# Second normalisation and router logits per batch inside the attention, and an unrolled expert stage whose first tiles start there

### What does this kernel compute?

```python
# x: 8 batches x 256 tokens x 256, fp32; attention: 16 query heads, 4 key/value heads, D = 128
h = layernorm(x) * (1 + ca) + sa                # modulation rows per batch, from silu(c) @ wmod
q, k, v = h @ wq, h @ wk, h @ wv                # q, k rotated, divided by their norm, scaled
p = softmax(mask(tanh(q @ k.T * scale / 50) * 50))      # window |i - j| <= 128
x = x + ga * ((p @ v) @ wo)
h = layernorm(x) * (1 + cb) + sb                # the second normalisation
w = router(h @ Wr)                              # sigmoid, zone, exp, top 2 fallback: 8 weights a token
gate, up = h @ Wg[e], h @ Wu[e]                 # e = 0..7, F = 256; experts 0, 1 also + (h @ Ga) @ Gb
out = sum_e w[e] * ((silu(gate) * up) @ Wd[e])
x = x + gb * out
```

### Which lines change?

The normalisation statistics, rows, transposes, modulation and logits of batch b are now done in slots 4, 5 and 6 of batch b+1 (`second`), on the shared `ps_turn` banks and in the `xn` buffer; those of batch 7 come in the expert stage. The experts are reordered so that the two with low-rank parts are third and fourth. The 32 tiles of the expert stage run in the order of `TILES`: the first three token groups of experts 0 and 1, then the last group of both, then all others, unrolled with no loops. Eight half steps of gate and up and six of down go into slots 59 to 65 (`SLOT_UP`, `SLOT_DOWN`), with the splits of `h2` and of the first two experts and the routing of the first 1,536 tokens; the other 512 tokens are routed in tiles 5 and 6. For the first 14 half steps silu is made of Tanh (ScalarE) and one more VectorE operation. The first expert of each token group writes `acc` instead of adding to it, and the memset of `acc` is gone. Buffers of the new work lie in attention buffers that are free by then, so the expert stage uses the PSUM banks of the attention. The gate rows are loaded batch by batch.

```diff
-ORDER = (NL, *range(NL), *range(NL + 1, NE))
+ORDER = (NL, NL + 1, *range(NL), *range(NL + 2, NE))
+LOW = {e: n for e, n in enumerate(ORDER) if n < NL}
...
+LATE = NT // 4 - 1
+TILES = [(e, n) for e in range(2) for n in range(LATE)] + [(0, LATE), (1, LATE)] + [(e, n) for e in range(2, NE) for n in range(NT // 4)]
+FIRST_OF = {e: min(m for m, tile in enumerate(TILES) if tile[0] == e) for e in range(NE)}
+LAST_OF = {e: max(m for m, tile in enumerate(TILES) if tile[0] == e) for e in range(NE)}
+
+SLOT_UP = {59: [0], 60: [1], 61: [2], 62: [3], 63: [4], 64: [5, 6], 65: [7]}
+SLOT_DOWN = {61: [0], 62: [1], 63: [2], 64: [3], 65: [4, 5]}
+NEXT = 4
+SMOOTH = 14
+SLOT_H2 = {56: [0], 57: [1], 59: [2, 4], 60: [3, 5], 63: [6]}
+SLOT_EXPERT = {57: [(0, 0)], 58: [(0, 1)], 60: [(0, 2)], 62: [(1, 0), (1, 1)], 63: [(1, 2)]}
+SLOT_ROUTE = {59: [0], 60: [1, 2]}
+
+LATE_ROUTE = {NEXT + 1: [0], NEXT + 2: [1, 2]}
+LOW_STEPS = {NEXT + 1: [0], NEXT + 2: [1, 2], NEXT + 4: [3], NEXT + 5: [4, 5]}
+EXPERT_STEPS = {FIRST_OF[e] - 1 if e == 2 else FIRST_OF[e] - 2: [e] for e in range(2, NE)}
+TOKENS = (slice(0, 4 * LATE), slice(4 * LATE, NT))
+STEPS = 28
+BATCH_OF_H2 = [b for s in sorted(SLOT_H2) for b in SLOT_H2[s]] + [B - 1]
+SHARED = 60
+
+
 def rot_of(p):
 
     return ROT.index(PROJ[p])
...
+def second(s, place):
+
+    b, i = divmod(s, SLOTS)
+    return b - 1 if i == place and 1 <= b < B else None
...
+        here = [("o", s - 2)] if live(s - 2) else []
+        here += [("h", s // SLOTS + 1)] if turns_h(s) else []
+        here += [("r", b, r) for b, r in turns_of(s)]
+        here += [("h2", second(s, 5))] if second(s, 5) is not None else []
+        here += [("l", second(s, 6))] if second(s, 6) is not None else []
+        for key in here:
+            order.append((key, 0 if s > SHARED else (order[-1][1] + 1) % 2))
+    return order + [(("h2", B - 1), 0), (("l", B - 1), 0)]
...
+def up_pair(g):
+
+    return 0 if g < 2 * LATE else (g + 1) % 2
+
+
+def down_bank(d):
+
+    return 0 if d < 4 else d % 2
...
+        h2_hi = [place(f"h2_hi{n}", [P, KT, 2 * S], F32R, w_at + n * BLOCK) for n in range(4)]
+        h2_lo = [place(f"h2_lo{n}", [P, KT, 2 * S], F32R, w_at + (CHUNKS + n) * BLOCK) for n in range(4)]
+        acc = [place(f"acc{n}", [P, 4, E], F32, offset) for n, offset in enumerate((hf_at, qT_at, qT_at + 4 * 4 * E, k_at[1]))]
...
+        ps_g = [ps_proj[:, 0, :], ps_s[:, 0, :]]
+        ps_u = [ps_proj[:, 1, :], ps_s[:, 1, :]]
+        ps_d = [ps_turn[:, 1, :], ps_o[:]]
...
+            expert(0)
+            for b in range(2, B):
+                sp.wait_ge(y_gated, b - 1)
+                gate(b)
+            sp.wait_ge(h2_split, 1 + max(BATCH_OF_H2.index(b) for b in (4, 5)))
+            expert(1)
+            sp.wait_ge(we_split, 3)
+            expert(2)
...
+            def turn_h2(b):
+                bank = bank_of(("h2", b))
+                bank_free(TURN[("h2", b)], bank)
+                pe.wait_ge(ln2_done, TT * b + TT)
+                for k in range(KT):
+                    for t in range(TT):
+                        mm = pe.transpose(ps_turn[:, bank, k * S + t * P:k * S + (t + 1) * P], xn[:, t, k * P:(k + 1) * P], ident[:])
+                mm.then_inc(h2_turned, 1)
+
+            def router_logits(b):
+                bank = bank_of(("l", b))
+                bank_free(TURN[("l", b)], bank)
+                pe.wait_ge(h2_mod, 2 * b + 2)
+                pe.wait_ge(small_in, 48)
+                for t in range(TT):
+                    for k in range(KT):
+                        mm = pe.matmul(ps_turn[:, bank, t * NE:(t + 1) * NE], h2f[b][:, k, t * P:(t + 1) * P], wr[:, k, :],
+                                       start=(t == 0 and k == 0), stop=(k == KT - 1), skip_group_check=True)
+                mm.then_inc(logits_ready, 1)
+
+            def up(g):
+                m, f = divmod(g, 2)
+                e, n = TILES[m]
+                if m == FIRST_OF[e]:
+                    pe.wait_ge(we_split, 3 * e + 2)
+                if e == 0:
+                    pe.wait_ge(h2_split, 1 + max(BATCH_OF_H2.index(b) for b in (2 * n, 2 * n + 1)))
+                pair = up_pair(g)
+                if (was := last_with(up_pair, g)) is not None:
+                    pe.wait_ge(mid_done, was + 1)
+                elif pair == 0:
+                    pe.wait_ge(rotated, NR * B)
+                else:
+                    pe.wait_ge(exp_done, ALL)
+                for dst, w0 in ((ps_g[pair], 0), (ps_u[pair], 2)):
+                    for k in range(KT):
+                        mm = three(dst, we_hi[e % 2][:, w0 + k, f * P:(f + 1) * P], we_lo[e % 2][:, w0 + k, f * P:(f + 1) * P],
+                                   h2_hi[n][:, k, :], h2_lo[n][:, k, :], k == 0, k == KT - 1)
+                    mm.then_inc(gu_ready, 1)
+
+            def down(d):
+                m, half = divmod(d, 2)
+                e, n = TILES[m]
+                bank = down_bank(d)
+                pe.wait_ge(we_split, 3 * e + 3)
+                pe.wait_ge(mid_split, 2 * m + 2)
+                if (was := last_with(down_bank, d)) is not None:
+                    pe.wait_ge(acc_done, 2 * was + 2)
+                elif bank == 0:
+                    bank_free(len(TURN_LIST), 1)
+                else:
+                    pe.wait_ge(o_rows_ready, TT * ALL)
+                for t in range(2):
+                    at_t = slice((2 * half + t) * P, (2 * half + t + 1) * P)
+                    for f in range(2):
+                        mm = three(ps_d[bank][:, t * E:(t + 1) * E], mid_hi[:, m % 2, f, at_t], mid_lo[:, m % 2, f, at_t],
+                                   we_hi[e % 2][:, 4 + f, :], we_lo[e % 2][:, 4 + f, :], t == 0 and f == 0, f == 1)
+                mm.then_inc(down_ready, 1)
+
...
+                for g in SLOT_UP.get(s, ())[:1]:
+                    up(g)
...
+                if (b2 := second(s, 5)) is not None:
+                    turn_h2(b2)
+                if (b2 := second(s, 6)) is not None:
+                    router_logits(b2)
+                for d in SLOT_DOWN.get(s, ()):
+                    down(d)
                 if live(s - 2):
                     out_proj(s - 2)
-
-            pe.wait_ge(stage_a_done, 1)
-            turn_h2(0)
-            for n in range(1, 4):
-                turn_h2(n)
-                router_logits(n - 1)
-            router_logits(3)
-            for i in range(3):
-                low_rank(i)
-            pair(0, True)
-            with pe.Fori(1, NE // 2 - 1) as j:
-                pair(j, False)
-            pair(NE // 2 - 1, False)
-            down(NE - 1, 1, 3)
+            for m in range(NEXT, len(TILES)):
+                up(2 * m)
+                if m == NEXT + 1:
+                    router_logits(B - 1)
+                up(2 * m + 1)
+                if m == NEXT:
+                    turn_h2(B - 1)
+                down(2 * m - 2)
+                down(2 * m - 1)
+                for i in LOW_STEPS.get(m, ()):
+                    low_rank(i)
+            down(2 * len(TILES) - 2)
...
+            def gate_of(g):
+                f, pair = g % 2, up_pair(g)
+                act.wait_ge(gu_ready, 2 * g + 1)
+                if g >= 2:
+                    act.wait_ge(mid_done, g - 1)
+                if g < SMOOTH:
+                    act.activation(silu[:, f, :], ps_g[pair], ACT.Tanh, scale=0.5).then_inc(silu_done, 1)
+                else:
+                    act.activation(silu[:, f, :], ps_g[pair], ACT.Silu).then_inc(silu_done, 1)
+
+            def mid_head(g):
+                m, f = divmod(g, 2)
+                act.wait_ge(mid_done, g + 1)
+                if m >= 2:
+                    act.wait_ge(down_ready, 2 * m - 2)
...
+            def second_rows(b):
+                dve.wait_ge(ln2_rstd, b + 1)
+                dve.wait_ge(h_turned, min(b + 3, B))
+                for t in range(TT):
+                    tt = TT * b + t
+                    dve.tensor_scalar(xn[:, t, :], x_all[:, tt, :], mv2[:, tt, 0:1], rstd2[:, tt:tt + 1],
+                                      ALU.subtract, ALU.mult).then_inc(ln2_done, 1)
+
...
+            def product(g):
+                f, pair = g % 2, up_pair(g)
+                dve.wait_ge(gu_ready, 2 * g + 2)
+                dve.wait_ge(silu_done, g + 1)
+                if g >= 2:
+                    dve.wait_ge(mid_split, g - 1)
+                if g < SMOOTH:
+
+                    dve.scalar_tensor_tensor(mid[:, f, :], silu[:, f, :], 1.0, ps_g[pair], ALU.add, ALU.mult).then_inc(smooth_done, 1)
+                    dve.wait_ge(smooth_done, g + 1)
+                    dve.tensor_tensor(mid[:, f, :], ps_u[pair], mid[:, f, :], ALU.mult).then_inc(mid_done, 1)
+                else:
+                    dve.tensor_tensor(mid[:, f, :], ps_u[pair], silu[:, f, :], ALU.mult).then_inc(mid_done, 1)
+
+            def mid_tail(g):
+                m, f = divmod(g, 2)
+                dve.wait_ge(mid_hi_done, g + 1)
+                if g < SMOOTH:
```

(279 more changed lines are left out.)

574 lines of the change are left out of this document (186 added, 388 removed).

### What did one profiled run look like?

One profiled execution on the slowest core, in us unless ns is written; L12 is line 12 of the kernel. 1 busy time (PEld: TensorE's weight loads), 2 busy tenths in 40 slices (PEclk: granted clock), 3 DMA queues, 4 the chain that ended last, 5 costly groups with the idle time before them and its releaser, 6 DMA issues.

```text
span 870.3 us, 14203 instructions
## 1 busy us (share of the span) xinstructions
PE 819.0 (94%) x5118; PEld 726.0 (83%) x5118; DVE 556.4 (64%) x1116; ACT 390.4 (45%) x588; POOL 352.7 (41%) x474
## 2 busy tenths in 40 slices
PE   8889999999999999999999986795999999999996
PEld 7678989989989989899899875785788888888885
DVE  4688686686686686685775734538555565555657
ACT  3565555555555555455554541523232332332321
POOL 2787587576676686675685623000000000000000
PEclk8999999999999999999999999577999999999999
DMA  8201200000000000000000000310100101100001
GB/s 318 84 26 39 78 8 1 2 2 1 1 2 1 2 1 1 2 1 2 1 2 1 2 1 8 79 37 0 37 6 32 37 1 37 36 0 0 1 25 73
DMA packets 7470, 21.42 MB, mean 25 GB/s; under 512 B 1384, under 2 KB 3560, under 8 KB 7280
## 3 DMA queue, kind: packets, MB, share of 16 engines
q1 hardware_dynamic: 6832, 20.31, 6.8%
q10 hardware_dynamic: 576, 0.28, 0.1%
HBM read 18.47 MB, written 2.11 MB: 24 GB/s over the span
## 4 chain that ended last, share of the span: by engine, by line
PE 83%; DVE 11%; issue 2%; POOL 1%; DMA 1%; ACT 1%; ACTq 0%; POOLq 0%; DVEq 0%
PE ps_o L481 13%; PE ps_proj L380 4%; PE ps_proj L382 4%; PE ps_proj L381 4%; PE ps_g L380 3%; PE ps_turn L425 3%; PE ps_g L382 3%; PE ps_g L381 3%; PE ps_u L382 3%; PE ps_u L380 3%; PE ps_u L381 3%; PE ps_d L380 3%; PE ps_d L381 3%; PE ps_d L382 3%; PE ps_y L380 3%; PE ps_y L381 3%
## 5 line engine op out<-in xcount | busy, mean ns | idle before, releaser
L481 PE MATMUL ps_o<-vaug,probs 128*128 128x129 f32 x1024 | 135.8, 275 | 8.3 <-DVE o_rows L940 6.7
L481 PEld LDWEIGHTS ps_o<-vaug,probs 128*128 128x128 f32 x1024 | 128.1, 191 | 15.6 <-issue 8.9
L734 ACT ACTIVATE ps_s<-ps_s 128x1024 f32<-128x1024 f32 x64 | 64.6, 1009 | 133.0 <-PE ps_s L382 133.0
L1205 POOL TENSOR_TENSOR root<-ssq,powers 128x4 f32<-128x4 f32 x80 | 82.7, 1034 | 83.5 <-DVE ssq L908 83.0
L936 DVE RECIPROCAL rden<-ps_o 128x2 f32<-128x2 f32 x128 | 21.7, 170 | 147.0 <-PE ps_o L481 146.9
L1108 DVE TENSOR_TENSOR mid<-ps_u,silu 128x512 f32<-128x512 f32 x64 | 44.2, 691 | 111.0 <-PE ps_u L382 110.7
L827 ACT ACTIVATE silu<-ps_g 128x512 f32<-128x512 f32 x64 | 38.2, 598 | 154.0 <-PE ps_g L382 153.9
L1216 POOL TENSOR_TENSOR prod<-prod 128x512 f32<-128x512 f32 x80 | 103.4, 1293 | 0.0
L911 DVE TENSOR_TENSOR prod<-ps_proj,cs 128x1024 f32<-128x1024 f32 x80 | 97.2, 1215 | 0.0
L1221 POOL TENSOR_TENSOR rows<-prod,rnorm 128x512 f32<-128x512 f32 x80 | 88.4, 1105 | 15.1 <-POOL prod L1216 8.6
L380 PE MATMUL ps_proj<-w_hi,h_hi 128*128 128x512 f32 x192 | 83.2, 433 | 0.8 <-DVE w_lo L891 0.8
(11 more groups left out here) (150 smaller groups left out, 2004.1 us busy)
## 6 DMA issues: line engine op xcount, KB each, us to landing
raw_e<-in_we SPq DMA_DIRECT2D x8, 768.0 KB, 4.2
raw_p<-in_wqkv SPq DMA_DIRECT2D x6, 512.0 KB, 7.5
raw_e<-in_wo SPq DMA_DIRECT2D x4, 512.0 KB, 12.2
out<-acc SPq DMA_DIRECT2D x4, 512.0 KB, 2.6
x_all<-in_x SPq DMA_DIRECT2D x1, 1792.0 KB, 7.1
x_all<-in_wmod SPq DMA_DIRECT2D x1, 1024.0 KB, 9.9
gates_a<-gate_rows_dram SPq DMA_DIRECT2D x1, 1024.0 KB, 5.6
gates_b<-gate_rows_dram SPq DMA_DIRECT2D x1, 1024.0 KB, 6.9
```

Of the source, the lines that this page charges most:

```text
L481: mm = pe.matmul(ps_o[:, h * (D + 1):(h + 1) * (D + 1)], probs[:, s % 2, at:at + P], vaug[:, b % 2, k, i // 2, :], start=(h == 0 and k == ...
L734: act.activation(ps_s[:], ps_s[:], ACT.Tanh).then_inc(tanh_done, 1)
L1205: pool.tensor_tensor(root[:, n % 2, :], ssq[:, n % 2, :], powers[:, 0:4], ALU.pow).then_inc(root_ready, 1)
```

### How long did it take before?

| | |
|---|---|
| time, median of 3 runs (lowest, highest) | 872.45 us (872.13, 873.22) |
| profiled execution, its own time / its span | 872.15 / 870.3 us |
| busy: PE / DVE / ACT / POOL | 819.0 / 556.4 / 390.4 / 352.7 us |
| mean granted TensorE clock | 0.971 of 2.4 GHz |
| idle PE in 500 to 540 us (last batch of the attention) | 7.5 us |
| first expert matmul at full rate of its stage / last wait of PE's tail | 573.84 us / 861 to 864 us |
| stretch from the last gated residual to the first expert matmul | 538.87 to 573.84 us |

### Did it help?

The edit saved 1.6% of the run time.

| | before | after |
|---|---|---|
| time, median (lowest, highest) | 872.29 us (871.89, 873.22) | 858.63 us (858.23, 859.33) |
| profiled execution, its own time / span | 872.15 / 870.3 us | 859.33 / 857.6 us |
| busy PE / DVE | 819.0 / 556.4 us | 809.3 / 578.5 us |
| mean granted TensorE clock | 0.971 | 0.985 |

The times are of four executions of each kernel. The ratio is 0.9842, 95% interval 0.9827 to 0.9858: the kernel became 13.7 us (1.6%) faster; 851 us was forecast.

The account below looks back on a forecast made before the run. TensorE was taken to bound the kernel on both sides, though not between the stages. 57 us removed less 18 to 19 of work left 38; waits of 8, 7 and 3 left 20 to 21 gained: 851 us, range 841 to 863.

Parts of the forecast that it names:

- What goes: Between the stages, around the routing and in the last batch: 35.0, some 16 and some 6 us go, 57 us.
- What comes back as work: On TensorE's path: 64 logit passes and 32 transposes, some 15 us, with low-rank products moved from the gap 18 to 19.
- Bank waits in earlier batches and clock lost: In batches ahead of the last: bank waits, and clock lost after stalls, cost 3 us.
- Waits in slots 59 to 65: Slots 59 to 65: some 8 us of TensorE stock against about 12 us of VectorE steps, plus Tanh passes; 8 us lost.
- The third expert behind the late routing: Tile 6: late routing and folds delay the split of the third expert, which tile 8 needs; 7 us.
- The end of the kernel stays as it is: Kernel end: claimed to stay unchanged, beside a net gain of 20 to 21 us.
- The way to the other side: Insertions wait on VectorE or transpose banks, 4 us a batch; late slots VectorE-bound, 25 lost; about 880 us; slower 0.03.

### Why the prediction came out 8 us too low

The main cause of the gain is that the stretch between the two stages was closed. Before, 35.0 us passed from the last gated residual (538.87 us) to the first expert matmul (573.84 us). TensorE was idle for 10.4 of them; in the other 24.6 us it ran small transposes, logits and low-rank products, mostly at the 1.2 GHz level (mean granted clock 0.62). After that, the routing held TensorE up for 9.3 us more, and the clock fell again behind it (0.57 in 600 to 610 us); this wait did not go, it came back inside the attention as one of 10.1 us. From the scores of slot 56 to the last matmul the kernel took 384.4 us before and 354.5 after: 9.9 us less idle time and 20.0 us less busy time. The attention before that point became 17.2 us longer, which leaves 12.7 us between the profiled runs. By runs, the 13.7 us measured are two halves: with second normalisation, splits and routing moved but all expert tiles behind the attention (on both PSUM pairs) the kernel took 865.6 us, 6.9 us under before; the eight half steps of gate and up (a half step is one of the two halves f of a tile) and six of down inside the last slots bring the other 7.0 us. The parts of the first half (the order of the experts, the first expert writing `acc`, the gate rows loaded by batch) were not run one by one.

Point by point:

- **What goes, 57 us** (35 us of stretch between the stages, 16 of waits and half-rate work around the routing, 6 of idle time filled in the last batch). No run prices the sum by itself. It fits: the stretch is gone, TensorE is busy 189.8 of 190 us from 660 us on, and the half steps took 6.4 us of waits away and were worth 7.0 us where 6 us had been counted. One reading was off by 1 us: the last matmul before ended at 862.9 us, not at 863.9, so 18.3 and not 19.4 us stood above the even pace of the expert tiles.
- **What comes back as work, 18 to 19 us.** Too much for the work: four transposes took 0.41 us (150.01 to 150.42) and eight logit passes 0.81 us (start to start), 9.8 us for eight batches where 15 had been put. A transpose came out as priced; a logit pass was put at 0.19 us and took 0.10. 0.19 us is also what the 64 passes take in the kernel before (12.2 us), but there they stand in the stretch at the lower clock.
- **Bank waits in earlier batches and clock lost, 3 us.** This is one of the two steps that failed. Each of the six batches ahead of slot 56 made the attention 2.8 us longer, of which 1.2 us is work. (Another 0.5 us was there at slot 0 already.) The largest part of the rest is one wait: the new transposes stood in the same slot as those of the key rows, two turns behind them, and waited until VectorE had read their shared bank, 5.0 us in six waits. With the transposes put behind the output projection the kernel took 852.4 us, 6.2 us less, 1.0 us a batch; the wait for the first normalisation's rows fell from 5.7 to 4.3 us along with it. Some 0.6 us a batch beyond the work stayed, which no run takes apart.
- **Waits in slots 59 to 65, 8 us.** This is the other step that failed. It counted 8 us of TensorE work in stock against 12 us of VectorE steps. VectorE's length was right: the block ran from 540.8 to 552.3 us. The stock wasn't there: VectorE runs behind TensorE by most of a slot, so when it reached the routing at the end of its slot 60, TensorE had only the rest of the half step of slot 61 left, about 2 us. It stood idle for 10.1 us, and came back at the 1.2 GHz level: from 553.05 to 558.32 us it took 5.3 us for what takes 2.8 us at full rate (0.89 us of weighted sums, 0.41 of transposes, 1.5 of down matmuls). With the routing cut in pieces over two slots, the kernel took 853.3 us, 5.4 us less, and 4.7 us of waits stayed in that place. The half steps themselves are not the cause: without any of them the wait was 11.0 us. Slot 58 has another wait of 2.7 us, which the sum put at nothing: VectorE comes late there from the splits of `h2` and of an expert and meets the residual. TensorE then ran 1.6 us longer than at full rate (from 517.3 to 521.8 us), in this profile. The wait is there without the early half steps too (TensorE busy 5.33 of 8 us in 508 to 516 us in both).
- **The third expert behind the late routing, 7 us.** Right: TensorE waits 5.0 us for `we_lo` until 640.45 us, and the first gate and up products behind it take 4.4 us in place of 2.8 (12 matmuls at 0.23 us):

```profile
640.45 0.80 PE L468 MATMUL ps_s<-h_hi,we_hi 128*128 128x512 f32 x1 [4.99 <-DVE we_lo L1118]
```

- **The end of the kernel stays as it is.** Right: 7.4 us behind the last matmul in both.
- **The way to the other side** (the inserted work costs 4 us a batch and slots 59 to 65 are bound by VectorE, 880 us; given 3 per cent) was nearer than that in one half: 2.8 us a batch were paid.

The two failed steps cover the miss of 7.6 us: with the routing in pieces and the new transposes behind the output projection, both at once, the kernel took 846.9 us, 11.8 us less than the change as it stands. The sum had allowed 11 us for both together. The runs and the trace show 9.6 us beyond work in the attention (2.8 less 1.2 us, six times), 12.8 us idle in the last batch's slots (10.1 and 2.7) and 4.1 us of half-rate work behind those two waits (2.5 and 1.6): some 26 us, 15 more than allowed. The 5 us that the logits and transposes took less hid a third of that, so the forecast stood closer than its waits deserved. The remaining 2 to 3 us lie in terms that no run prices.

### What carries over to other kernels?

A block of small dependent steps on a helper engine costs the bottleneck its length less the work that the bottleneck has in stock at the moment when the helper reaches it: here a block of 11.5 us met 2.1 us of stock, and the wait was 10.1 us with the two steps that followed the block. Read both engines' positions at the same microsecond, not the slot numbers in the code. A new transpose in a shared, alternating PSUM bank is to be put where the bank's last reader is long done, which here was one step later in the same slot and worth 6.2 us over the kernel. An ablation must keep what the ablated part was laid out for: taking the early half steps out alone cost 21.2 us, of which 14.2 us came from the single PSUM pair and the single down bank that only their interleaving had made harmless.

### What did the runs show of the hardware?

VectorE and GpSimd held each other up, in this trace. The residual add of two SBUF operands takes 0.69 us as a median, and took 1.70 us in slot 58 of the kernel after, where GpSimd had begun its own add just before. VectorE's rows first, then GpSimd's:

```profile
512.85 1.70 DVE L1067 TENSOR_TENSOR x_all<-x_all,ygated 128x512 f32<-128x512 f32 x1
514.58 0.75 DVE L1070 BATCH_NORM_STATS2 stats<-x_all 128x6 f32<-128x256 f32 x2
```

```profile
512.56 0.20 POOL L1352 TENSOR_TENSOR roote<-root,powers 128x4 f32<-128x4 f32 x1
512.72 1.27 POOL L1361 TENSOR_TENSOR prod<-prod 128x512 f32<-128x512 f32 x1
```

GpSimd's add ends at 513.99 us, VectorE's 0.56 us later, as if it had waited for it and then run. A split of `h2` at 502.23 us took 1.43 us (median 0.68) in the same way, beside a GpSimd add from 501.84 to 503.12 us. The other way round, the GpSimd operation behind that add started at 503.20 us, while the split still ran (to 503.66 us), and took 1.37 us (median 1.04). In the kernel before, the same residual add (494.33 us) ran beside a GpSimd power of 4 columns (493.88 to 494.90 us), was over ahead of GpSimd's add at 495.12 us, and took 0.69 us.

The Trainium skill, in the page "SBUF — State Buffer", section "SBUF: two separate sides", says that a VectorE instruction with two SBUF inputs and a GpSimd instruction that reads SBUF lock a shared pair of ports for their whole length, and the one that comes second is blocked. The trace agrees for the VectorE add and split of 512 columns, to within some 0.15 us of overlap; in the kernel before, the power of 4 columns did not slow the residual add that began inside its row of 1.02 us, so as far as this row shows the lock was not held for all of it. How much of TensorE's 2.7 us wait in slot 58 comes from it was not tried; the 1.0 us by which this add was longer is the most that this row can explain.

From 80 us to the last matmul the clock fell only behind the longer waits: the granted clock was 0.76 in 540 to 556 us with 10.1 us idle, 0.79 in 636 to 644 us with 5.0 us idle and 0.79 in 516 to 524 us behind 2.7 us idle, while its mean stayed at 1.00 in 80 to 500 us, where the waits for the bank are 0.8 us each. Behind a wait of 2.7 us it need not fall. The same wait of slot 58 stands in the profiles of all six kernels that have the change or a variant of it, and the clock fell behind it in three of them (the change as it stands, the routing in pieces, no early half steps on both banks) and stayed at 1.00 in the other three.
